# Scalars per batch in three tiles, weight rows re-ordered by turns of 16, and a new order of calls

### What does this kernel compute?

```python
# x: (4, 256, 256), ctx: (4, 256, 128); E = 64 experts in G = 8 groups of GS = 8; I = 176, so G * I = 1408
q, k = ctx @ Wq.T + bq, ctx @ Wk.T + bk
x = x + tanh(g_xattn) * einsum('bln,bmn->blm', layernorm(x), softmax(q @ k.T))
h = layernorm(x).reshape(-1, 256)
scores = softmax(h @ gate_w.T)                   # (N, 64)
w_e = scores where among the 8 largest, else 0
flat = w_e[:, inv_map]                           # (N, 8, 8)
scalar = flat.sum(-1)                            # one scalar per token and group
soft = softmax(where(flat == 0, -1e9, flat))
xg = h[:, None, :] + einsum('ngi,ghi->ngh', soft, mask_up_w)
g = einsum('ngh,gih->ngi', xg, gate_proj_w)
u = einsum('ngh,gih->ngi', xg, up_proj_w)
d = einsum('ngi,ghi->ngh', silu(g) * u, down_proj_w)
x = x + tanh(g_ffn) * einsum('ng,ngh->nh', scalar, d)
```

### Which lines change?

The rows of GI are stored in a new order: within a stack of four groups, 16 rows of each group take turns. A chunk of 128 rows then holds each of the four groups twice, in the same pattern in all chunks of a stack, so that a batch needs three tiles of scalars (first stack, the chunk across both, second stack). The scalars are written by one store and read by three loads per batch. mu_block runs over four groups with matmuls of a quarter piece each, on columns taken 16 at a time. The weights come in pieces of 256, 448, 320 and 384 columns; they were four of 352. inv_map comes as columns of misc. The lists of all engines and of the loads have a new order; the loop for the later batches keeps its order.

```diff
-PIECES = 4
-PIECE = GI // PIECES
-BLOCK = 16
-BLOCKS = GI // BLOCK
-Q = P // BLOCK
+
+TURN = 16
+RUN = SG * TURN
+
+STARTS = (0, 2 * P, EDGE, 8 * P, GI)
+PIECES = len(STARTS) - 1
+WIDEST = max(b - a for a, b in zip(STARTS, STARTS[1:]))
+
+
+TURNS = P // TURN
+KINDS = 3
...
+def turns():
+
+    run, turn, i = np.meshgrid(np.arange(GI // RUN), np.arange(SG), np.arange(TURN), indexing="ij")
+    runs = GI // RUN // 2
+    group, inner = run // runs * SG + turn, run % runs * TURN + i
+    return (group * INNER + inner).reshape(-1)
...
-        inv_i, inv_f, inv_n = sb("inv_i", [P, E], I32), sb("inv_f", [P, E]), sb("inv_n", [P, E])
+        mu_hi = sb("mu_hi", [P, 2, WIDEST], F16)
+        inv_i = misc_sb[:, K_INV:MISC_END].bitcast(I32)
+        inv_f, inv_n = sb("inv_f", [P, E]), sb("inv_n", [P, E])
-        scalT = sb("scalT", [TB * G, B, P])
-        rows = sb("rows", [P, ROW_SLOTS, NJ, L])
+        scalT = sb("scalT", [2 * TURNS * TB, B, P])
+        rows = sb("rows", [P, ROW_SLOTS, KINDS, L])
...
-        WARM_UP = 26
+        WARM_UP = 24
...
-                for t in range(TB):
-                    sp.dma_start(scal_dram[b, :, t * P:(t + 1) * P].rearrange("(g r) t -> g r t", g=G),
-                                 scalT[t * G:(t + 1) * G, b:b + 1, :].to_broadcast([G, INNER // BLOCK, P])
-                                 ).then_inc(s_scD, 16)
-                sp.wait_ge(s_scD, 16 * TB * (b + 1))
-                for i in range(UNITS):
-                    if b >= ROW_SLOTS:
-                        sp.wait_ge(s_a, UNITS * (b - ROW_SLOTS) + i + 1)
-                    for c in chunks_of(i):
-                        sp.dma_start(rows[:, b % ROW_SLOTS, c, :],
-                                     scal_dram[b, c * Q:(c + 1) * Q, :].rearrange("q (a t) -> q a t", a=1)
-                                     .to_broadcast([Q, BLOCK, L])).then_inc(s_rows[b % ROW_SLOTS][i], 16)
+                sp.dma_start(scal_dram[b].rearrange("r (t n) -> (r t) n", t=TB), scalT[:, b, :]).then_inc(s_scD, 16)
+                sp.wait_ge(s_scD, 16 * (b + 1))
+                if b >= ROW_SLOTS:
+                    sp.wait_ge(s_a, UNITS * (b - ROW_SLOTS + 1))
+                for kind in range(KINDS):
+                    first = kind * TURNS // 2
+                    sp.dma_start(rows[:, b % ROW_SLOTS, kind, :],
+                                 scal_dram[b, first:first + TURNS, :].rearrange("r (a t) -> r a t", a=1)
+                                 .to_broadcast([TURNS, TURN, L])).then_inc(s_rows[b % ROW_SLOTS][kind], 16)
...
-            sp.dma_start(inv_i[:, :], inv_map.partition_broadcast(P)).then_inc(ld["inv"], 16)
+            load(ld_ctx[1], at[1], at[1] + O_X)
             load(ld_x[0], at[0] + O_X, at[0] + O_XT)
-            load(ld_ctx[1], at[1], at[1] + O_X)
+            load_weights(0, 1)
+            load_weights(0, 0)
+            load(ld_xT[0], at[0] + O_XT, at[1])
             load(ld_x[1], at[1] + O_X, at[1] + O_XT)
-            load_weights(0, 0)
+            load_weights(1, 1)
+            load_weights(1, 0)
+            load(ld_xT[1], at[1] + O_XT, at[2])
             load_weights(2, 0)
-            load_weights(0, 1)
-            load(ld_xT[0], at[0] + O_XT, at[1])
-            load(ld_xT[1], at[1] + O_XT, at[2])
-            load_weights(1, 1)
+            load_weights(2, 1)
+            load(ld_ctx[2], at[2], at[2] + O_X)
+            load_weights(3, 0)
             load_weights(3, 1)
-            load_weights(1, 0)
-            load_weights(3, 0)
-            load(ld_xT[3], at[3] + O_XT, at[4])
+            load(ld_x[2], at[2] + O_X, at[2] + O_XT)
             load_down(0, 0, 4)
-            load(ld_ctx[2], at[2], at[2] + O_X)
-            load(ld_ctx[3], at[3], at[3] + O_X)
-            load(ld_x[2], at[2] + O_X, at[2] + O_XT)
-            load_weights(2, 1)
             load(ld_xT[2], at[2] + O_XT, at[3])
             load_down(1, 4, NJ)
+            load(ld_ctx[3], at[3], at[3] + O_X)
             load(ld_x[3], at[3] + O_X, at[3] + O_XT)
+            load(ld_xT[3], at[3] + O_XT, at[4])
 
             scalar_rows(0)
             scalar_rows(1)
+            scalar_rows(2)
             store(0)
-            scalar_rows(2)
+            store(1)
             scalar_rows(3)
-            store(1)
             store(2)
             store(3)
             sp.wait_ge(s_st, 16 * T)
...
-                for h in range(2):
-                    g = 2 * p + h
-                    dst = bank[MU_BANK[n % 2]][:, h * INNER:(h + 1) * INNER]
-                    cols = slice(g * INNER, (g + 1) * INNER)
+                first = p // 2 * SG
+                for g in range(first, first + SG):
+                    def turns_of(tile):
+                        return tile.rearrange("p (r g i) -> p r g i", g=SG, i=TURN)[:, :, g - first, :]
+
+                    dst = turns_of(bank[MU_BANK[n % 2]][:, 0:size(p)])
                     for k in range(KD):
-                        pe.matmul(dst, pad_window(k, g), w_hi[w][:, k, cols], start=(k == 0), stop=False)
-                        i = pe.matmul(dst, pad_window(k, g), w_lo[w][:, k, cols], start=False, stop=(k == KD - 1))
+                        pe.matmul(dst, pad_window(k, g), turns_of(w_hi[w][:, k, columns(p)]), start=(k == 0), stop=False)
+                        i = pe.matmul(dst, pad_window(k, g), turns_of(w_lo[w][:, k, columns(p)]),
+                                      start=False, stop=(k == KD - 1))
                 i.then_inc(s_mup, 1)
...
             project(0)
+            project(1)
             energy(0)
-            project(1)
+            energy(1)
             att_transpose(0)
-            energy(1)
             mix(0)
             mu_block(0, 0)
+            mu_block(0, 1)
             att_transpose(1)
-            mu_block(0, 1)
             xh2_transpose(0)
             mix(1)
+            logits(0)
             early_x(0, 1)
-            logits(0)
-            mu_block(1, 0)
-            early_x(0, 0)
             early_x(1, 0)
             we_transpose(0)
+            mu_block(1, 0)
             gather(0)
+            mu_block(1, 1)
+            early_x(1, 1)
+            scalar_transpose(0)
+            early_x(0, 0)
             xh2_transpose(1)
-            mu_block(1, 1)
-            scalar_transpose(0)
-            early_x(1, 1)
+            stack_transpose(0)
             mu_block(2, 0)
-            stack_transpose(0)
-            project(2)
             mu_block(2, 1)
             early_soft(0, 0)
+            early_soft(1, 0)
+            logits(1)
             early_soft(0, 1)
-            logits(1)
             early_soft(1, 1)
+            project(2)
             mu_block(3, 0)
-            early_soft(1, 0)
-
+
+            mu_block(3, 1)
+            energy(2)
             unit(2, 0)
             unit(3, 0)
             unit(2, 1)
-            energy(2)
+            unit(3, 1)
+            unit(4, 1)
+            unit(5, 1)
             we_transpose(1)
-            mu_block(3, 1)
-            unit(3, 1)
+            att_transpose(2)
+            gather(1)
+            unit(4, 0)
+            unit(5, 0)
+            mix(2)
+            scalar_transpose(1)
             down(0)
-            unit(4, 0)
-            gather(1)
-            att_transpose(2)
-            unit(4, 1)
             down(1)
-            unit(5, 1)
-            unit(5, 0)
-            scalar_transpose(1)
-            mix(2)
             down(2)
             stack_transpose(1)
             down(3)
...
@@ ScalarE @@
+            q_copy(0)
             mask_gw_hi()
-            q_copy(0)
+            k_copy(1)
+            q_copy(1)
             exps(0)
             weight_hi(0, 0)
-            k_copy(1)
-            q_copy(1)
             attT_copy(0)
+            exps(1)
             weight_hi(1, 0)
-            exps(1)
+            weight_hi(0, 1)
             mu_high(0)
+            mu_high(1)
             weight_hi(1, 1)
-            weight_hi(0, 1)
-            mu_high(1)
             attT_copy(1)
...
@@ GpSimd, scale_rows @@
-                pool.wait_ge(s_rows[b % ROW_SLOTS][i], 16 * len(chunks_of(i)) * (b // ROW_SLOTS + 1))
-                by_row = rows[:, b % ROW_SLOTS, 2 * i:2 * i + len(chunks_of(i)), :].rearrange("p c t -> p (c t)")
-                pool.tensor_tensor(act32[:, n % SLOTS, 0:wide], act32[:, n % SLOTS, 0:wide], by_row, ALU.mult
-                                   ).then_inc(s_a, 1)
+                kinds = [kind_of(c) for c in chunks_of(i)]
+                for kind in sorted(set(kinds)):
+                    pool.wait_ge(s_rows[b % ROW_SLOTS][kind], 16 * (b // ROW_SLOTS + 1))
+                by_row = rows[:, b % ROW_SLOTS, kinds[0]:kinds[-1] + 1, :].to_broadcast([P, len(kinds), L])
+                act = act32[:, n % SLOTS, 0:wide].rearrange("p (c t) -> p c t", t=L)
+                pool.tensor_tensor(act, act, by_row, ALU.mult).then_inc(s_a, 1)
...
             expert_onehot()
+            gain(0)
             mask_gw_lo()
-            gain(0)
             pads()
```

(224 more changed lines are left out.)

### What does the profiler show before the change?

How to read it: one execution, slowest core, us unless ns; L and a number is a source line. 1 busy time by engine, 2 the same in 40 slices (tenths; PEclk the granted TensorE clock), 3 DMA queues, 4 the chain that set the end, 5 groups by cost and what they waited for, 6 DMA issues and landing times.

```text
span 145.1 us, 3131 instructions
## 1 busy us (share of the span) xinstructions
PE 133.7 (92%) x1174; PEld 115.7 (80%) x1174; DVE 86.2 (59%) x208; ACT 64.4 (44%) x154; POOL 83.8 (58%) x107
## 2 busy tenths in 40 slices
PE   6488689889999899999999999999999999999982
PEld 6356478767888698888989889997998988888861
DVE  0058987986896589683667586547388232523322
ACT  4038675358676844334644234344333415332120
POOL 5383596105599969778456337546465634655570
PEclk9999999999999999999999999999999999999999
DMA  1999991001451000254200002540000156400002
GB/s 31 330 405 398 389 403 64 0 2 25 154 189 66 0 2 16 71 176 160 76 5 0 0 10 64 179 174 2 5 0 0 32 181 210 153 5 0 0 0 72
DMA packets 11375, 14.69 MB, mean 101 GB/s; under 512 B 1056, under 2 KB 8928, under 8 KB 11360
## 3 DMA queue, kind: packets, MB, share of 16 engines
q1 hardware_dynamic: 11072, 14.03, 27.4%
q10 hardware_dynamic: 288, 0.46, 1.1%
HBM read 13.08 MB, written 1.41 MB: 100 GB/s over the span
## 4 chain that ended last, share of the span: by engine, by line
PE 68%; DMA 7%; DVE 6%; ACT 6%; POOL 5%; issue 4%; SPq 1%; POOLq 1%; DVEq 0%; ACTq 0%
PE bank L300 16%; PE bank L302 16%; PE bank L301 16%; PE bank L432 5%; PE bank L342 4%; DMA tok_sb<-in_tok 4%; POOL act L858 3%; PE bank L319 3%; PE bank L310 2%; PE bank L326 2%; DMA rows<-scal_dram 2%; DMA scal_dram<-scalT 2%; ACT att L596 1%; PE bank L375 1%; POOL down_hl L849 1%
## 5 line engine op out<-in xcount | busy, mean ns | idle before, releaser
L858 POOL TENSOR_TENSOR act<-act,rows 128x512 f32<-128x512 f32 (+1 forms) x24 | 28.3, 1180 | 22.1 <-DVE act L1058 20.7
L864 POOL TENSOR_TENSOR a_lo<-act,a_hi 128x512 f16<-128x512 f32 (+1 forms) x24 | 26.1, 1089 | 14.5 <-ACT a_hi L678 14.5
L1054 DVE SCALAR_TENSOR_TENSOR act<-act,bank 128x512 f32<-128x512 f32 (+1 forms) x24 | 15.4, 640 | 30.6 <-ACT act L672 30.5
L678 ACT CAST a_hi<-act 128x512 f16<-128x512 f32 (+1 forms) x24 | 14.0, 583 | 35.4 <-POOL act L858 35.4
L300 PE MATMUL bank<-down_hl,a_hi 128*128 128x256 f16 x88 | 24.0, 272 | 0.7 <-POOL a_lo L864 0.5
L300 PE MATMUL bank<-xT_hi,up_hi 128*128 128x256 f16 x88 | 24.0, 273 | 0.0
L301 PE MATMUL bank<-xT_lo,up_hi 128*128 128x256 f16 x88 | 24.0, 273 | 0.0
L302 PE MATMUL bank<-xT_hi,up_lo 128*128 128x256 f16 x88 | 24.0, 273 | 0.0
L302 PE MATMUL bank<-xT_hi,gate_lo 128*128 128x256 f16 x88 | 24.0, 273 | 0.0
L300 PE MATMUL bank<-xT_hi,gate_hi 128*128 128x256 f16 x88 | 24.0, 273 | 0.0
L301 PE MATMUL bank<-xT_lo,gate_hi 128*128 128x256 f16 x88 | 24.0, 273 | 0.0
(11 more groups left out here) (120 smaller groups left out, 265.1 us busy)
## 6 DMA issues: line engine op xcount, KB each, us to landing
rows<-scal_dram SPq DMA_DIRECT2D x44, 128.0 KB
w<-in_weights SPq DMA_DIRECT2D x8, 352.0 KB, 7.7
tok_sb<-in_tok SPq DMA_DIRECT2D x8, 256.0 KB, 8.0
out<-tok_sb SPq DMA_DIRECT2D x8, 128.0 KB, 1.8
down<-in_downT SPq DMA_DIRECT2D x1, 896.0 KB, 11.8
down<-in_downT SPq DMA_DIRECT2D x1, 512.0 KB, 9.7
tok_sb<-in_tok SPq DMA_DIRECT2D x3, 128.0 KB, 9.4
scal_dram<-scalT SPq DMA_DIRECT2D x8, 44.0 KB
```

The lines of the kernel that those rows point to most:

```text
L678: act.copy(a_hi[:, n % A_SLOTS, 0:width(n)], act32[:, n % SLOTS, 0:width(n)]).then_inc(s_ahi, 1)
L858: pool.tensor_tensor(act32[:, n % SLOTS, 0:wide], act32[:, n % SLOTS, 0:wide], by_row, ALU.mult).then_inc(s_a, 1)
L864: pool.tensor_tensor(a_lo[:, n % A_SLOTS, 0:wide], act32[:, n % SLOTS, 0:wide], a_hi[:, n % A_SLOTS, 0:wide], ALU.subtract).then_inc(s_alo, 1)
L1054: dve.scalar_tensor_tensor(act32[:, slot, 0:wide], act32[:, slot, 0:wide], 1.0, bank[GATE[r]][:, 0:wide], ALU.add, ALU.mult).then_inc(s_gp, 1)
```

### What were the times without the change?

| what | value |
|---|---|
| median of 3 runs | 146.82 us (146.75 to 147.39) |
| profiled execution | 146.92 us, of which the span is 145.1 us |
| busy in the span: TensorE (PE) | 133.7 us, 92% |
| VectorE (DVE), GpSimd (POOL), ScalarE (ACT) | 86.2, 83.8, 64.4 us |
| the chain that ended last, by engine | PE 68%, DMA 7%, DVE 6%, ACT 6%, POOL 5%, issue 4% |
| granted TensorE clock | full in all but the last slices |
| rows<-scal_dram | 44 transfers of 128 KB |
| scal_dram<-scalT | 8 transfers of 44 KB |

### What did the forecast say?

TensorE was taken to bound the kernel, never idle from 50 us, so only earlier idle time could pay. 1.2 + 1.0 - 1.0 - 0.2 = 1.0 us off 146.82 gave 145.8 us, between 143.6 and 147.7.

### What happened to the run time?

The edit saved 3.4% of the run time.

| | before | after |
|---|---|---|
| median | 147.10 us (146.75 to 147.68, 4 runs) | 142.19 us (141.61 to 142.67, 4 runs) |
| ratio | | 0.9661, 95% interval 0.9607 to 0.9714 |
| span of the profiled execution | 145.1 us | 139.7 us |
| PE busy | 133.7 us | 130.9 us |
| rows<-scal_dram | 44 transfers | 12 transfers |

What follows compares the result with a forecast made beforehand.

Steps and rivals of the forecast that it cites:

- the mu blocks: TensorE's mu blocks: twice the matmuls at a quarter piece each, same columns; put at 0.2 us of loss.
- the stretch before 20 us: TensorE before 20 us: 1.0 us gained from an attention transpose's wait, 1.0 us lost by project(1) going ahead of energy(0).
- "The change can pay only through TensorE's idle time before 50 us": TensorE is never idle from 50 us, its matmuls there unchanged; only earlier idle time, 2.2 us between 20 and 50, can shrink.
- "project(1) ahead of energy(0) costs 1.0 us": Before 20 us: project(1) takes 1.70 us, some filling a wait for copies of q and k; 1.0 us delays the first batch.
- "The 1.47 us wait for the second attention transpose goes": Before 20 us: VectorE scales batch 1 ahead of batch 0's residual, so TensorE's 1.47 us wait should go; 1.0 us gained.
- The term after 20 us: Between 20 and 50 us: earlier rows and logits let TensorE take back 1.2 of 2.2 us of idle time.
- about 2.5 us for the first row: Scalars' way through HBM: one store and three loads bring the first row 1.5 us sooner, the logits order about 1 more.
- logits ahead of early_x: Order of calls on TensorE between 20 and 50 us: logits(0) before early_x brings the first row about 1 us sooner.

### Why was the prediction wrong?

The forecast was 145.8 us, 1.0 us faster, from 1.2 us of idle time after 20 us, 1.0 us from a wait for the second attention transpose, less 1.0 us for moving project(1) ahead of energy(0) and 0.2 us for the mu blocks. Measured were 142.19 us, 4.9 us faster (ratio 0.9661).

**The step that failed is the stretch before 20 us.** There the forecast set 1.0 us of gain against 1.0 us of loss, with durations taken from the kernel before, and put the load of inv_map at nothing. In the traces the first work behind the second mix, attention's last step for batch 1, starts at 18.58 us and not at 22.36. That is 3.78 us of the 5.4 us by which the span is shorter.

**The main cause** there is that the broadcast load of inv_map, 32 KB, one row of 256 B to each of 128 partitions, is gone from the head of the load queue. Putting inv_map among the constants, with nothing else changed, makes the kernel 1.4% (2.0 us) faster. With its load put back into the whole change the kernel is 1.1% (1.6 us) slower, and in its trace the first work behind the second mix starts at 21.99 us, only 0.37 us sooner than in the kernel before. The load held back the first load (first projection at 5.94 us before, 4.05 us after) and the others with it: from 2 to 4 us all loads moved 49 and 132 GB/s, and 218 and 385 GB/s with inv_map among the constants. And TensorE did its first work at a lower rate: project(0), energy(0) and project(1) together took 5.81 us before and 3.64 us after.

Two more parts of like size belong to the 4.9 us: the scalars' way with the row order and the pieces, 1.6 us, and the order of calls and loads, some 1.0 us. The three add up to 4.2 to 4.6 us. The last two were in the forecast, though not at these sizes: with the load of inv_map put back, the change still takes 2.3% off, 3.4 us by the ratio, where 1.0 us was forecast. The trace of that kernel shows 1.9 us of shorter span, 0.37 us in the head and most of the rest in idle time after 20 us; two of its other executions were 1.5 us faster than the traced one, and why stays open. So the traced pair overstates what the load of inv_map costs, and the 1.6 us by the ratio is the better figure.

**"The change can pay only through TensorE's idle time before 50 us" was half right.** From 50 to 75 us TensorE is busy 25.00 us of 25 in both kernels. But its busy time fell too, from 133.7 to 130.9 us, and 2.48 us of that up to the first work behind the second mix (16.38 to 13.90 us), mostly because matmuls at the lower rate last longer. I took 1.70 us for project(1) as the cost of its work, when the profile had a group of matmuls of the same shape, energy(1), at 1.10 us. With 42 warm-up matmuls in the kernel before and nothing else, project(0) goes from 2.07 to 1.13 us and the kernel gains 0.7%, 1.0 us.

The granted clock in the rows is 1.00 for all of the head, before and after, and so does not show this; the durations do. One fp32 matmul of 256 columns takes 631 ns up to about 11.8 us in the kernel before and 379 ns from then on; after, the change comes near 5.1 us. The 26 warm-up matmuls of 128 columns take 2.96 us, 0.11 us each; later, matmuls of 256 columns in the same type also start 0.11 us apart (19.04 and 19.15 us after). Twice the columns in the same time fits the two levels, 1.2 and 2.4 GHz. Ahead of the late rise TensorE had waited 1.81 us between the warm-up and the first projection and 0.66 us for the copies of q and k; ahead of the early one it waited only 0.14 us. The Trainium skill, "TensorE: Matmul & The Clock Gate", Part 1 (What's actually happening), says that the array idles at 1.2 GHz, is given 2.4 GHz once it has been at work, and that the moment of the rise varies from run to run. The traces agree on the rates, and the moment varied here too, between kernels: 42 warm-up matmuls took 4.66 us in three kernels and 3.92 us in a fourth, where the rate rose among them.

**"project(1) ahead of energy(0) costs 1.0 us" held at the lower rate only.** In the whole change with the load of inv_map put back, energy(0) starts 3.58 us after the first projection (5.93 to 9.51 us), 0.85 us more than the 2.73 us before: the term as forecast. In the whole change, with 8 pieces back to back in 2.58 us and the rate rising within them, it is 2.42 us (4.05 to 6.47). With 42 warm-up matmuls, so at the full rate, it is 1.87 us with the new order and 1.73 us with the old: a cost of 0.14 us. The mechanism was right, and the price belonged to a rate that the new head left.

**"The 1.47 us wait for the second attention transpose goes" was right, and gained little.** That transpose no longer waits (14.35 us after). The next one, of the normalised x, now waits 1.37 us for VectorE at 16.36 us, since VectorE's residual of batch 0, which it needs, now stands behind the scaling of batch 1. The wait moved: from the start of mix(0) to the first work behind mix(1) it is 8.09 us before (14.27 to 22.36) and 7.92 us after (10.66 to 18.58), 0.17 us where I had put 1.0.

**The term after 20 us was nearly right, in its place and its causes.** I took 1.2 of 2.2 us of idle time; the profile has 0.64 us left, 1.56 us less. The shorter way of the scalars pays through GpSimd as argued: with 42 warm-up matmuls and the old order of calls, it makes the kernel 1.1% (1.6 us) faster, and TensorE's idle time between 30 and 50 us falls from 1.13 to 0.03 us, though in the traced executions 0.7 us of head differ too. The row load is issued 7.85 us sooner in the whole change (27.58 for 35.43 us). Of that 3.78 us is the sooner head, so 4.07 us is its own way, where I had estimated about 2.5 us for the first row.

**The order of calls by itself** is worth some 1.0 us (ratio 0.9642 against 0.9707 with 42 warm-up matmuls, intervals overlapping). In the traces it shows between 20 and 30 us, where the forecast had logits ahead of early_x: TensorE is idle there for 1.19 us with the new rows and the old order, and for 0.40 us with the new order.

The mu blocks cost about what was put. By their starts, the quarter-piece matmuls of the four new pieces take 0.46, 0.78, 0.57 and 0.68 us, and each of the four old pieces 0.61 us; over both weight matrices that is 0.1 us more, for 0.2 us forecast.

### What carries over to other kernels?

Before counting waits in the middle of a kernel, look at what its first instruction waits for, and at how fast the bytes come in the first microseconds: here a small broadcast load at the head of a queue cost every load behind it, and those on another queue, 1.6 to 2.0 us, no less than the new order of all calls gave. Compare the duration of the same matmul early and late; where they differ by nearly two, the early durations are no price for a term of the sum, since the rate may not stay. Filling the gap between the warm-up and the first work with further warm-up matmuls gave 1.0 us here, though the first work began no sooner. A wait that a new order removes is often found again one step on.

### What did the runs show of the hardware?

- A 32 KB broadcast load on one queue held up a load on another engine's queue: 49 GB/s in all from 2 to 3 us against 218 without it, and 23 against 225 when it was put back into the whole change. Whether the rows of 256 B, the one source row read 128 times, or the mere place at the head does it was not tried apart.
- The start of the first projection is not by itself what counts. With 42 warm-up matmuls the whole change starts it at 5.63 us and not at 4.05, and the ratio is 0.9642 against 0.9661, no difference beyond the intervals. With the load of inv_map on its queue the start is 5.93 us and the ratio 0.9772; there the rate is the lower one and the other loads are late too.
- The rise of TensorE's rate was not fixed by TensorE's own work alone. In four kernels the same 42 warm-up matmuls began at 1.17 us; in three they took 4.66 us, in the fourth 3.92 us. Whether this is what spreads the runs of one kernel (144.09 to 146.08 us with inv_map among the constants and nothing else) is not shown, since each kernel has one trace.
- The granted clock in the rows was 1.00 through the slow first work, but it did show a later fall: with the whole change and 42 warm-up matmuls it was 0.65 from 12 to 14 us and 0.50 from 14 to 16 us, after TensorE had been busy for 2.28 us of the 4 before. mix(0) took 3.38 us there, and 1.99 us in the whole change.
